# Attention on Trainium2: value products on 64-row halves, projections in batches

**Profiler page.** The page is one execution under the profiler, slowest core; times in us unless marked ns, Lnnn a source line. Parts: engine busy times, 40 slices in busy tenths (PEclk is TensorE's granted clock), DMA queues, the critical chain, the costliest instruction groups (busy, mean ns, idle before and its releaser), DMA issues.

```text
span 2079.4 us, 33269 instructions; the slowest of 8 cores (2042.0 to 2079.4 us)
## 1 busy us (share of the span) xinstructions
PE 1869.9 (90%) x11122; PEld 877.7 (42%) x11122; DVE 788.7 (38%) x1356; ACT 1339.9 (64%) x1480; POOL 331.8 (16%) x373
## 2 busy tenths in 40 slices
PE   3877998993999999999999999996569999999995
PEld 3655233231334334334334234222236666666652
DVE  5885244341325335344344335133530222321224
ACT  1223997992999999999999999994343333233220
POOL 3332000006000000100100000011451122222112
PEclk9878999996999999999999999999789999999998
DMA  7765436434536754553644535469885556555531
GB/s 192 193 188 93 62 41 77 61 42 41 56 42 76 103 61 62 64 74 42 76 62 52 71 42 62 62 81 175 231 262 202 196 187 216 184 184 208 181 132 66
DMA packets 58810, 234.10 MB, mean 113 GB/s; under 512 B 14960, under 2 KB 15344, under 8 KB 55440
## 3 DMA queue, kind: packets, MB, share of 16 engines
q0 software_dynamic: 26064, 137.02, 39.4%
q1 hardware_dynamic: 30272, 93.35, 14.8%
q10 hardware_dynamic: 2304, 1.50, 0.3%
HBM read 286.21 MB, written 97.68 MB: 185 GB/s over the span
## 4 chain that ended last, share of the span: by engine, by line
PE 82%; DMA 5%; DVE 5%; issue 3%; another core or an unknown queue 2%; ACT 1%; ACTq 1%; POOL 1%; DVEq 0%; SPq 0%; POOLq 0%
PE sc L772 16%; PE acc L800 16%; PE yp L656 12%; PE zp L643 11%; PE acc L810 11%; PE fb L687 8%; PE fb L694 6%; DMA xr<-xseq 2%; DMA w1r<-w1bf 1%; PE lgp L736 1%; PE fb L705 1%; ACTq L887 1%; DVE bn L1058 1%; DMA res_scr<-rt 1%
## 5 line engine op out<-in xcount | busy, mean ns | idle before, releaser
L923 ACT ACTIVATE P<-sc,negm 128x1024 bf16<-128x1024 f32 x1024 | 1100.7, 1123 | 119.9 <-PE sc L772 80.7
L772 PE MATMUL sc<-QT,KT 64*128 64x512 bf16 x2048 | 401.2, 387 | 33.7 <-ACT P L923 12.9
L800 PE MATMUL acc<-P,V 128*128 128x512 bf16 x1024 | 400.8, 391 | 10.2 <-DVE stA L1151 9.7
L810 PE MATMUL acc<-P,V 128*128 128x512 bf16 x1024 | 390.4, 381 | 0.9 <-DVE stB L1153 0.9
L643 PE MATMUL zp<-xeT,w1r 128*128 128x288 bf16 x2048 | 293.9, 289 | 14.7 <-DMA w1r<-w1bf 8.6
L656 PE MATMUL yp<-wo,hT 128*128 128x512 bf16 x1152 | 285.3, 379 | 0.0
L870 ACT ACTIVATE hT<-zp,b1s 128x288 bf16<-128x288 f32 (+2 forms) x256 | 119.7, 468 | 250.6 <-PE zp L643 244.7
L687 PE MATMUL fb<-xnT,wqkv 128*128 128x512 bf16 x768 | 258.5, 391 | 0.0
L772 PEld LDWEIGHTS sc<-QT,KT 64*128 64x128 bf16 x2048 | 101.7, 92 | 363.9 <-issue 329.1
L643 PEld LDWEIGHTS zp<-xeT,w1r 128*128 128x128 bf16 x2048 | 201.1, 99 | 111.9 <-issue 18.4
L553 POOL DMA_DIRECT2D w1bf<-w_c x128 | 62.1, 495 | 912.8 <-ACT P L923 910.6
(11 more groups left out here) (121 smaller groups left out, 1238.6 us busy)
## 6 DMA issues: line engine op xcount, KB each, us to landing
w1bf<-w_c POOLq DMA_DIRECT2D x128, 512.0 KB
w1r<-w1bf SPq DMA_DIRECT2D x128, 512.0 KB
xt<-xseq SPq DMA_DIRECT2D x32, 512.0 KB, 4.9
xb_scr<-xbt POOLq DMA_DIRECT2D x16, 512.0 KB, 5.3
wo<-wo_c POOLq DMA_DIRECT2D x8, 1024.0 KB, 51.7
xr<-xseq SPq DMA_DIRECT2D x16, 512.0 KB, 5.4
res_scr<-rt POOLq DMA_DIRECT2D x16, 512.0 KB, 6.5
xn_scr<-xnf POOLq DMA_DIRECT2D x16, 256.0 KB, 5.7
```

The costliest lines, as they stand in the source:

```text
L772: ins = te.matmul(sc[n % 2][:, h * 512:(h + 1) * 512], KT[g % 2][h * 64:(h + 1) * 64, c * 128:(c + 1) * 128], QT[g % 2][h * 64:(h + 1) * 6 ...
L800: ins = te.matmul(acc[0][:, :], V[g % 2][:, c * 192:c * 192 + 128], P[n % 4][:, 0:512], start=(c == 0), stop=(c == 31))
L810: te.matmul(acc[1][:, :], V[g % 2][:, c * 192 + 64:c * 192 + 192], P[n % 4][:, 512:1024], start=(c == 0), stop=(c == 31)).then_inc(s_V, 1)
L923: se.activation(out=P[n % 4][:, :], in_=sc[n % 2][:, :], func=AF.Exp, bias=negm[g % 2][:, :], scale=0.125).then_inc(s_P, 1)
```

**Timings so far.**

| what | before |
|---|---|
| median of 3 runs | 2,074.88 us |
| the profiled execution: its own time / its span | 2,080.94 us / 2,079.4 us |
| spans of the 8 cores | 2,042.0 to 2,079.4 us |
| TensorE busy (matmuls) | 1,869.9 us, 90% |
| ScalarE busy | 1,339.9 us, 64% |
| VectorE busy | 788.7 us, 38% |
| chain that ended last: TensorE | 82% |
| exp of 1,024 tiles: busy / ScalarE idle before them | 1,100.7 us / 119.9 us |

**Task.**

```python
xn = layernorm(x)                                   # x: (4, 4096, 1024)
# attention: 16 heads of 64
Q, K, V = heads(xn @ Wq + bq), heads(xn @ Wk + bk), heads(xn @ Wv + bv)
attn = softmax(Q @ K.T / 8)
a = relu(merge(attn @ V) @ Wo + bo)
a = (a - mean(a)) * rsqrt(var(a) + 1e-5)
# feed-forward: each token through the one expert with the highest router logit
e = argmax(xn @ Wr.T)
f = gelu(xn @ W1[e] + b1[e]) @ Wo2 + bo2 + xn
out = x + a + layernorm(f) * gamma + beta
```

**Modification.** The value products of a chunk become four matmuls on 64-row halves instead of two on 128 rows. Two chunks are taken at a time: scores, one half of the two chunks' values, the other scores, the other half of the values. Of two neighbouring matmuls each takes another half of the rows and another bank; a semaphore `s_X` keeps the halves that add to the same bank apart. The units of the next pair's projections come in 32 batches, one at every fourth chunk, where they were spread over the chunks with six times the weight at the first chunk of a block. `P` has 6 tiles instead of 4, the drain of a block moves to the start of the next, and `bos` gets another place in memory and a later load.

```diff
 def fill_plan(g):
-    weight = [6.0 if n % 32 == 0 else 1.0 for n in range(128)]
-    total = sum(weight[:126])
-    plan, at, acc = [], 0, 0.0
+    plan, at = [], 0
     for n in range(128):
-        acc += weight[n] if n < 126 else 0.0
-        upto = min(len(units), int(round(acc / total * len(units))))
+        upto = (n // 4 + 1) * len(units) // 32 if n % 4 == 0 else at
         plan.append(units[at:upto])
         at = upto
...
-        P = [sb(st_c, f"P{j}", 1024, BF16) for j in range(4)]
+        P = [sb(st_c, f"P{j}", 1024, BF16) for j in range(6)]
...
+            def values(n, rows, h):
+                c = n % 32
+                lo = rows * 64
+                first = rows == 0 if h == x else rows == 1
+                return te.matmul(acc[h][:, :],
+                                 V[(n // 128) % 2][lo:lo + 64, c * 192 + h * 64:c * 192 + h * 64 + 128],
+                                 P[n % 6][lo:lo + 64, h * 512:(h + 1) * 512],
+                                 start=(c == 0 and first), stop=(c == 31 and not first))
...
-            for n in range(1024):
...
+            for p in range(513):
+                n = 2 * p
+                a = n - 2
                 g, r = divmod(n, 128)
+                x = (p + 1) % 2
+                if n < 1024:
+                    te.wait_ge(s_P, n + 1)
                 if n + 2 < 1024:
                     scores(n + 2)
+                if a >= 0:
...
+                    copied(idx[a // 128][("V", (a % 32) // 4)])
...
+                    if a % 32 == 0 and a > 0:
+                        te.wait_ge(s_cp, 2 * (a // 32))
+                    values(a, 0, x)
+                    values(a, 1, 1 - x)
+                    values(a + 1, 0, x)
+                    values(a + 1, 1, 1 - x).then_inc(s_X, 1)
+                if n + 3 < 1024:
+                    te.wait_ge(s_P, n + 2)
+                    scores(n + 3)
+                if a >= 0:
+                    te.wait_ge(s_X, p)
+                    values(a, 0, 1 - x)
+                    values(a, 1, x)
+                    values(a + 1, 0, 1 - x)
+                    values(a + 1, 1, x).then_inc(s_V, 1)
+                if g < NP - 1:
+                    if r == 0:
+                        te.wait_ge(s_w[(g + 1) % 2], 48 * ((g + 1) // 2 + 1))
+                    for key, u in plans[g][r]:
                         unit(g + 1, key, u)
...
-                if n >= 4:
-                    se.wait_ge(s_V, n - 3)
+                if n >= 6 and n % 2 == 0:
+                    se.wait_ge(s_V, n // 2 - 2)
                 se.wait_ge(s_S, n + 1)
-                se.activation(out=P[n % 4][:, :], in_=sc[n % 2][:, :], func=AF.Exp,
+                se.activation(out=P[n % 6][:, :], in_=sc[n % 2][:, :], func=AF.Exp,
...
-                if c == 31:
-                    drain(q)
+                if c == 0 and q >= 1:
+                    drain(q - 1)
```

More of the change, by code:

```diff
@@ L162, in build @@
         idxs = sb(ctx, "idxs", NBLK, I32)
-        bos = sb(ctx, "bos", D, F32)
         st_x = ExitStack()
@@ L238, in build @@
         st_c.close()
+        st_b.close()
+        st_b = ExitStack()
+        sb(st_b, "upto_sqq", 18 * 1024, BF16)
+        bos = sb(st_b, "bos", D, F32)
         st_b.close()
@@ L291, in build @@
         s_P = sem("s_P")
-        s_VA = sem("s_VA")
+        s_X = sem("s_X")
         s_V = sem("s_V")
@@ L426, in _ @@
             sp_ffn_lists(sy, 0)
-            sy.wait_ge(s_V, 1024)
+            sy.wait_ge(s_F, n_groups)
+            sy.wait_ge(s_sqr, 12 + 3 * (NP - 1))
+            sy.dma_start(out=bos[:, :], in_=bo_h[:, :]).then_inc(s_bos, 16)
+            sy.wait_ge(s_V, 512)
             for tt in range(2):
@@ L791, in _ @@
                 if n + 2 < 1024:
                     scores(n + 2)
[L793 to L801, removed]
@@ L802, in _ @@
-                if c == 31:
-                    ins.then_inc(s_VA, 1)
-                if c == 0:
-                    for key, u in late[:2]:
-                        unit(g + 1, key, u)
[L807 to L813, removed]
+                if a >= 0:
+                    if n == 1024:
+                        te.wait_ge(s_P, 1024)
+                    copied(idx[a // 128][("V", (a % 32) // 4)])
+                    if a == 0:
+                        te.wait_ge(s_lg, 1)
+                    if a % 32 == 0 and a > 0:
[4 more added lines that the diff above has]
+                    values(a + 1, 1, 1 - x).then_inc(s_X, 1)
@@ L887, in _ @@
                 se.dma_start(out=dst[:, :], in_=src[:, :]).then_inc(s_cst, 16)
-            se.dma_start(out=bos[:, :], in_=bo_h[:, :]).then_inc(s_bos, 16)
             xview = xnT[:, :].rearrange("p (k r) -> p k r", r=S)
@@ L1146, in drain @@
             def drain(q):
-                ve.wait_ge(s_VA, q + 1)
+                ve.wait_ge(s_V, 16 * (q + 1))
                 if q >= 1:
@@ L1151, in drain @@
                 ve.tensor_copy(out=stA[:, :], in_=acc[0][:, :]).then_inc(s_cp, 1)
-                ve.wait_ge(s_V, 32 * (q + 1))
                 ve.tensor_copy(out=stB[:, :], in_=acc[1][:, :]).then_inc(s_cp, 1)
@@ L1210, in _ @@
                             slots()
+            drain(31)
             for step in range(7):
@@ L1215, in _ @@
             ve.wait_ge(s_bos, 16)
-            ve.wait_ge(s_V, 1024)
+            ve.wait_ge(s_V, 512)
             def o_scale(tt):
```

**Forecast.** The prediction took ScalarE, starved behind each batch, to bound the changed kernel in place of TensorE: 65 us for 224 batches and 35 us for norm units, added to the kernel before, gave 2,170 us, range 2,070 to 2,225.

**Outcome.** Slower: a run takes 5.0% more time than it did.

The changed kernel takes 2,178.81 us (median of 4 runs, 2,178.32 to 2,179.50) against 2,075.36 us for the kernel before, measured beside it: a ratio of 1.0501, 95% interval 1.0480 to 1.0521. It is slower by 103 us.

What follows compares the result with a forecast made beforehand.

Steps and rivals of the forecast that it cites:

- TensorE sets the pace before: Between 560 and 1,260 us of the kernel before, only TensorE was said to set the pace, at 1.148 us a chunk.
- ScalarE's floor is 1.02 us a chunk: In the exps, where no projections run, ScalarE was said to make a tile every 1.02 us at best.
- 64-row value products cost the same columns: In the value products, the split was said to cost no more columns if both row halves run side by side.
- Fewer mode switches: On TensorE, two switches a chunk become two every four chunks, about 0.11 us each; four chunks fit into 4.1 us.
- ScalarE stands 0.80 us behind each batch: At each projection batch, 2.84 us pass where ScalarE has 2.04 us of work; four chunks take 4.88 against 4.59 us.
- Batches with several norm units: In the projection batches, some three per head pair wait for 0.69 us reductions: about 5 us a pair, 35 us over seven.
- The strongest way to the other side: At the batches, scores already wait and ScalarE keeps 1.02 us: gain 115 us, 1,960 us; chance of over 2% faster 0.17.
- The last pair of heads: In the last head pair, which has no batches, the pace was said to stay at the floor of 1.02 us.
- The two terms: Losses at the projection batches: 65 us from 224 batches that starve ScalarE, 35 us from batches with several norm units.

**Why the prediction was right.**

The main cause of the measured loss is that the projections now come in batches of about 1.2 us, and a batch stands between two score tiles. The kernel keeps scores only two tiles ahead of the exps, so ScalarE runs dry behind each batch. The kernel before with nothing changed but these batches took 2,177.78 us (1.0459 times the kernel before), where the whole change took 2,178.81 us (1.0501 times); ScalarE stood 223.2 and 223.6 us until scores came, where it had stood 80.7 us. With the new value products and the units spread as before, the kernel took 2,090.73 us, 1.0047 times the kernel before.

- *TensorE sets the pace before, and ScalarE's floor is 1.02 us a chunk.* Right. In the changed kernel ScalarE makes four tiles in 4.13 us with no gap in between, 1.01 us from one to the next.
- *64-row value products cost the same columns, as the two halves run side by side.* Right: four such matmuls have a record of 0.61 us, one more step of 0.22 us than the 0.39 us of the two score matmuls that run side by side; so a pair costs a step. The Trainium skill ("TensorE: Matmul & The Clock Gate", section "Part 3: Packing small matmuls — row/col tiling") says that several matmuls run concurrently in the array when it is addressed in tiles, and that they overlap where the row groups differ; this trace agrees, by that 0.61 us.
- *Fewer mode switches, so that four chunks of TensorE's work fit into 4.1 us.* Right as far as the timeline tells, and of no use. Added up in one period of the changed kernel, four steps of scores (0.21 to 0.33 us each), four of half values (0.43 us each), a switch (0.11 us) and 1.22 us from the start of a batch of five units to the next scores make 4.03 us, an estimate. The busy time does not show it: it fell from 140.00 to 126.00 us in a stretch of 140 us, but 113 tiles came out there instead of 122. With the new value products, and the units spread and the switches as before, a tile took 1.125 us of TensorE's busy time between 560 and 1,260 us, in the changed kernel 1.124 us.
- *ScalarE stands 0.80 us behind each batch, so that four chunks take 4.88 us.* Right in path and size. The forecast counted 2.84 us from the start of one exp, over the next scores, half the values and the batch, to the exp that waits, against 2.04 us of work in store. In one period of the changed kernel the exp starts at about 706.47 us, the scores at 706.81, the values at 707.03, the batch at 707.57, the next scores at 708.79 and the exp that waits at 709.29 us: 2.82 us. ScalarE stands about 0.7 us behind five units and 0.9 us behind six. Between 560 and 1,260 us there are 126 waits of 0.6 to 1.3 us, 98.4 us in all, 0.78 us each. Half the batch at every second chunk took the standing down to about 0.2 us behind most batches and the time to 2,098.63 us; twice the batch at every eighth made the standing 1.75 us and more, and the time 2,218.29 us.
- *Batches with several norm units add some 35 us, as two banks make them wait for their reductions.* Right. In the same 700 us the changed kernel has 12 waits of 1.8 us or more, 29.1 us in all, three in each of four head pairs, behind batches with three or four norm units. Less the 0.78 us that a common batch costs, that is 20 us: 4.9 us a pair, 35 us over seven. This was read from the trace and not isolated by a run.

The timeline of the changed kernel through such a batch:

```profile
695.08 0.40 PE L697 MATMUL fb<-wqkv,xnT 128*128 128x128 bf16 x4
695.32 0.38 PE L708 MATMUL fb<-sqq,bones 128*128 128x512 bf16 x1
...
696.53 0.38 PE L708 MATMUL fb<-sqq,bones 128*128 128x512 bf16 x1 [0.83 <-DVE V L1023]
...
697.13 0.38 PE L708 MATMUL fb<-sqq,bones 128*128 128x512 bf16 x1 [0.22 <-DVE mx L1031]
...
698.31 0.38 PE L708 MATMUL fb<-sqq,bones 128*128 128x512 bf16 x1 [0.80 <-DVE mx L1031]
698.80 0.38 PE L697 MATMUL fb<-wqkv,xnT 128*128 128x128 bf16 x4
699.12 0.39 PE L775 MATMUL sc<-QT,KT 64*128 64x512 bf16 x2
...
699.61 1.11 ACT L939 ACTIVATE P<-sc,negm 128x1024 bf16<-128x1024 f32 x1 [3.59 <-PE sc L775]
```

Six units take 4.0 us, because three of the four norm units wait for VectorE to empty the bank of two groups before; ScalarE stands for 3.59 us. Spread over the chunks, as before the change, the same units had a chunk's time each for that.

- *The strongest way to the other side was that the batch finds scores already waiting, 1,960 us.* It did not come about: between 560 and 1,260 us ScalarE made 556 tiles, so that there were some 139 batches, and it waited 138 times for 0.6 us or more.
- *The last pair of heads, which has no batches, stays at the floor.* Right: there the changed kernel makes 32 tiles in 32.27 us.

The two terms, 65 us for the common batches and 35 us for the norm units, come to 100 us, or 2,175 us; the forecast said 2,170 us, and the measured loss was 103 us. Without the excess of the norm units four chunks took 4.89 us on average between 560 and 1,260 us, where they had taken 4.62 us, which is 61 us over 224 batches. So both terms came out near their size, and the total is not two errors that cancel. What the prediction left out, and what the kernel with half the batch at every second chunk brought up, is TensorE's own sum: there two chunks with three units took 2.29 us of TensorE with no gap, more than the 2.04 us that ScalarE needs for two chunks, and the floor of 1.02 us a chunk was not reached.

Whether a third score tile would let the batches pay was not tried.

**What to carry to other kernels.**

Work that one engine does for later is only free while the engine that it feeds has enough in store: measure how long the fed engine can live on what lies ready (here two tiles, 2.04 us, less the way there and back, about 1.7 us by the forecast's sum) and keep each piece of filler under that. Bringing down the busy time of the limiting engine is no gain by itself; when its work is regrouped, look at the longest distance between two of the things that the next engine waits for. Units that share two banks should not stand beside each other when a slower engine empties the banks.

**What the runs showed that was not expected.**

All the kernels of this study stall between 475 and 550 us, at and after the time when GpSimd issues its 32 indirect DMAs of the slot lists (about 1 us each; from 495 us on in the changed kernel). In the kernel before, ScalarE stood 37.9 us there in 4 pieces (releaser "remote"), in the changed one 44.4 us in 2, and in the other four, with what is put to "issue" there, 30 to 45 us. TensorE's granted clock over 450 to 560 us was 0.80 and 0.78; in the kernel before, the step from two score matmuls to the next matmul had taken 0.32 us, and after the waits of some 6 us it took 0.54 us (521.01 to 521.55), until at 527.04 it was back at 0.32 us. What TensorE waited for there is not shown by the trace; it is no part of the change.
